# Depthwise convolution gate: six buffers of x moved whole, with a ring of three gated pairs

**Profiler page.** The page is one execution under the profiler, slowest core; times in us unless marked ns, Lnnn a source line. Parts: engine busy times, 40 slices in busy tenths (PEclk is TensorE's granted clock), DMA queues, the critical chain, the costliest instruction groups (busy, mean ns, idle before and its releaser), DMA issues.

```text
span 1003.8 us, 32329 instructions
## 1 busy us (share of the span) xinstructions
PE 944.1 (94%) x13824; PEld 613.9 (61%) x13824; DVE 932.1 (93%) x1989; ACT 659.8 (66%) x1186; POOL 803.8 (80%) x388
## 2 busy tenths in 40 slices
PE   0799999999999999999999999999999999999996
PEld 0466565666656655665665666565566666666675
DVE  5899989999999999999999999999999999999963
ACT  2666766766866766775665866766866766776770
POOL 0288888888888888887888888888888888888887
PEclk9999999999999999999999999999999999999998
DMA  9699999999999999999999999999999999999754
GB/s 352 257 339 369 356 357 375 391 394 372 385 382 382 374 375 371 382 379 378 367 354 376 374 386 388 369 368 378 368 382 384 378 392 380 384 377 380 294 206 199
DMA packets 60623, 362.73 MB, mean 361 GB/s; under 512 B 7104, under 2 KB 11328, under 8 KB 60480
## 3 DMA queue, kind: packets, MB, share of 16 engines
q1 hardware_dynamic: 60480, 360.67, 94.1%
HBM read 184.49 MB, written 176.16 MB: 359 GB/s over the span
## 4 chain that ended last, share of the span: by engine, by line
DVE 54%; DMA 27%; issue 7%; POOL 6%; PE 4%; SPq 0%; POOLq 0%; DVEq 0%; ACT 0%
DVE moments L228 26%; DVE t L284 23%; DMA x<-x_in 15%; DMA out<-x 12%; POOL x L464 6%; PE conv L380 4%; DVE moments L247 1%; DVE scratch L261 1%; DVE scratch L266 1%; DVE rstd L271 1%; DVE rstd_raw L257 1%; DVE scratch L239 1%; DVE offset L239 0%; PE averages L347 0%; DVE square_sum L252 0%
## 5 line engine op out<-in xcount | busy, mean ns | idle before, releaser
L464 POOL TENSOR_TENSOR x<-x,t 128x896 f32<-128x896 f32 x384 | 803.6, 2100 | 195.5 <-DVE t L284 194.9
L380 PE MATMUL conv<-g,weights 64*64 64x448 f32 (+1 forms) x12288 | 938.7, 450 | 15.4 <-DVE t L284 12.4
L380 PEld LDWEIGHTS conv<-g,weights 64*64 64x64 f32 x12288 | 581.1, 133 | 316.0 <-issue 191.0
L199 ACT ACTIVATE g<-x,shift,rstd 128x336 f32<-128x336 f32 x1024 | 581.5, 663 | 221.1 <-DVE t L284 218.7
L228 DVE BATCH_NORM_STATS2 moments<-x 128x6 f32<-128x336 f32 x1024 | 453.3, 496 | 24.2 <-DMA x<-x_in 23.1
L284 DVE SCALAR_TENSOR_TENSOR t<-conv,bias_plus_one,g 128x896 f32<-128x896 f32 x384 | 436.7, 1137 | 18.2 <-PE conv L380 17.9
L347 PEld LDWEIGHTS averages<-moments,matrices 64*64 64x64 f32 x1024 | 49.9, 136 | 39.0 <-issue 19.1
L192 ACT ACTIVATE std<-averages,eps 128x16 f32<-128x16 f32 x64 | 17.5, 273 | 85.1 <-PE averages L347 85.1
L347 PE MATMUL averages<-moments,matrices 64*64 64x16 f32 x1024 | 46.1, 204 | 27.4 <-DVE moments L228 27.3
L186 ACT ACTIVATE weights<-taps,tap_scale 128x504 f32<-128x504 f32 x96 | 61.4, 704 | 0.0
L347 PEld LDWEIGHTS averages<-square_sum,matrices 64*64 64x64 f32 x512 | 31.7, 134 | 26.9 <-DVE square_sum L252 22.6
(11 more groups left out here) (10 smaller groups left out, 5.9 us busy)
## 6 DMA issues: line engine op xcount, KB each, us to landing
x<-x_in SPq DMA_DIRECT2D x192, 896.0 KB, 7.7
out<-x SPq DMA_DIRECT2D x192, 896.0 KB, 7.2
taps<-taps_in SPq DMA_DIRECT2D x32, 252.0 KB, 8.0
matrices<-matrices_in SPq DMA_DIRECT2D x1, 64.0 KB, 4.2
masks<-masks_in SPq DMA_DIRECT2D x1, 1.5 KB, 4.0
alpha<-alpha_in SPq DMA_DIRECT2D x1, 0.5 KB, 4.1
bias<-bias_in SPq DMA_DIRECT2D x1, 0.5 KB, 5.4
```

What stands on the lines that cost most here:

```text
L199: last = nc.scalar.activation(g[:, u % G_SLOTS, :, b, 1:1 + PATCHES], x[:, u % X_SLOTS, :, b, :], ACT.Identity, scale=rstd[:, u % 2, b:b + ...
L380: return nc.tensor.matmul(conv[pair % PSUM_PAIRS][into * HALF:(into + 1) * HALF, j, :, first:last], weights[inputs, u // UNITS_PER_GROUP % ...
L464: nc.gpsimd.tensor_tensor(xp, xp, tp, ALU.add).then_inc(pair_added, 1)
```

**Starting point.**

| | before |
|---|---|
| median of 3 runs | 1005.0 us |
| profiled execution, its own time | 1005.59 us |
| its span | 1003.8 us |
| PE busy | 944.1 us (94%) |
| DVE busy | 932.1 us (93%) |
| POOL busy | 803.8 us (80%) |
| ACT busy | 659.8 us (66%) |
| DMA rate over the span | 361 GB/s |
| queue of x, out and taps, share of 16 engines | 94.1% |
| chain of waits, by engine | DVE 54%, DMA 27%, issue 7%, POOL 6%, PE 4% |
| granted PE clock | 0.997 |

**Reference program.**

```python
def _gn(v, G=32, eps=1e-5):              # mean and variance over H, W and 3 channels
    ...
    return ((g - m) / jnp.sqrt(s + eps)).reshape(v.shape)

def _L0_conv_ref(x, kernel, alpha, bias):   # kernel: 5 x 5 taps per channel
    conv = lax.conv_general_dilated(x, kernel[:, :, None, :], (1, 1), 'SAME',
                                    dimension_numbers=('NHWC', 'HWIO', 'NHWC'), feature_group_count=96)
    gate = conv * alpha[0, 0] + bias[0, 0]
    return gate * x + x

x = x + _L0_conv_ref(_gn(x), kernel, alpha, bias)
```

**Patch.** Each unit is loaded and stored by one transfer of 2.75 MB, with one semaphore per slot; only the last unit is stored in three parts. x has six slots in place of five, t three in place of four. In DRAM the layout is the same, seen as one row of 21.5 KB per partition and unit.

```diff
-CHUNKS = 3
-CHUNK_JOBS = JOBS // CHUNKS
-CHUNK_PAIRS = CHUNK_JOBS // 2
+LAST_STORES = 3
-X_SLOTS = 5
+X_SLOTS = 6
-T_SLOTS = 4
+T_SLOTS = 3
...
-            def load(u, c):
+            def load(u):
                 slot, visit = u % X_SLOTS, u // X_SLOTS
                 if visit:
-                    sp.wait_ge(x_stored[slot][c], visit * 16)
...
+                    sp.wait_ge(x_stored[slot], visit * 16)
+                sp.dma_start(x[:, slot].rearrange("p n b j -> p (n b j)"),
+                             x_in[u]).then_inc(x_loaded[slot], 16)
+
+            def store(u):
+                sp.wait_ge(pair_added, (u + 1) * PAIRS)
+                sp.dma_start(out[u], x[:, u % X_SLOTS].rearrange("p n b j -> p (n b j)")
+                             ).then_inc(x_stored[u % X_SLOTS], 16)
+
+            def store_part(u, c):
+                sp.wait_ge(pair_added, u * PAIRS + (c + 1) * PAIRS // LAST_STORES)
...
-            load(0, 0)
+            load(0)
             sp.dma_start(matrices[:], matrices_in).then_inc(constants_loaded, 16)
...
             load_taps(0)
             for u in range(1, X_SLOTS):
-                for c in range(CHUNKS):
-                    load(u, c)
+                load(u)
                 if u == 1:
                     load_taps(1)
-            for u in range(UNITS):
-                ahead = u + X_SLOTS - 1
-                more = u >= 1 and ahead < UNITS
-                if u >= 1:
-                    store(u - 1, 1)
-                if more:
-                    load(ahead, 0)
-                if u >= 1:
-                    store(u - 1, 2)
-                if more:
-                    load(ahead, 1)
-                if u % 2 == 1 and u // 2 + 2 < GROUPS:
+            for u in range(UNITS - 1):
+                store(u)
+                if u + X_SLOTS < UNITS:
+                    load(u + X_SLOTS)
+                if u % 2 == 0 and u // 2 + 2 < GROUPS:
                     load_taps(u // 2 + 2)
-                store(u, 0)
-                if more:
-                    load(ahead, 2)
-            store(UNITS - 1, 1)
-            store(UNITS - 1, 2)
+            for c in range(LAST_STORES):
+                store_part(UNITS - 1, c)
...
-                        for c in range(CHUNKS):
-                            dve.wait_ge(x_loaded[slot][c], (u // X_SLOTS + 1) * 16)
+                        dve.wait_ge(x_loaded[slot], (u // X_SLOTS + 1) * 16)
```

More of the change, by code:

```diff
@@ L91, in build @@
         newton_a, newton_b = scratch[:, 1, 0:UNIT_IMAGES], scratch[:, 2, 0:UNIT_IMAGES]
-        x_loaded = [[sem(f"x_loaded{s}_{c}") for c in range(CHUNKS)] for s in range(X_SLOTS)]
-        x_stored = [[sem(f"x_stored{s}_{c}") for c in range(CHUNKS)] for s in range(X_SLOTS)]
+        x_loaded = [sem(f"x_loaded{s}") for s in range(X_SLOTS)]
+        x_stored = [sem(f"x_stored{s}") for s in range(X_SLOTS)]
+        ends_stored = [sem(f"ends_stored{c}") for c in range(LAST_STORES)]
         taps_loaded = [sem(f"taps_loaded{s}") for s in range(W_SLOTS)]
@@ L117, in _ @@
         def _(sp):
-            def load(u, c):
+            def load(u):
                 slot, visit = u % X_SLOTS, u // X_SLOTS
                 if visit:
-                    sp.wait_ge(x_stored[slot][c], visit * 16)
[L122 to L132, removed]
+                    sp.wait_ge(x_stored[slot], visit * 16)
[7 more added lines that the diff above has]
+                sp.wait_ge(pair_added, u * PAIRS + (c + 1) * PAIRS // LAST_STORES)
+                size = JOBS // LAST_STORES
+                sp.dma_start(out[u, :, c * size * JOB:(c + 1) * size * JOB],
+                             x[:, u % X_SLOTS, c * size:(c + 1) * size].rearrange("p n b j -> p (n b j)")
+                             ).then_inc(ends_stored[c], 16)
             def load_taps(group):
@@ L144, in _ @@
             sp.dma_start(bias[:], bias_in.to_broadcast([P, 1])).then_inc(constants_loaded, 16)
-            load(0, 1)
-            load(0, 2)
             load_taps(0)
             for u in range(1, X_SLOTS):
-                for c in range(CHUNKS):
-                    load(u, c)
+                load(u)
                 if u == 1:
                     load_taps(1)
-            for u in range(UNITS):
-                ahead = u + X_SLOTS - 1
-                more = u >= 1 and ahead < UNITS
-                if u >= 1:
-                    store(u - 1, 1)
-                if more:
-                    load(ahead, 0)
-                if u >= 1:
-                    store(u - 1, 2)
-                if more:
-                    load(ahead, 1)
-                if u % 2 == 1 and u // 2 + 2 < GROUPS:
-                    load_taps(u // 2 + 2)
-                store(u, 0)
-                if more:
-                    load(ahead, 2)
-            store(UNITS - 1, 1)
-            store(UNITS - 1, 2)
+            for u in range(UNITS - 1):
[3 more added lines that the diff above has]
+                if u % 2 == 0 and u // 2 + 2 < GROUPS:
+                    load_taps(u // 2 + 2)
+            for c in range(LAST_STORES):
+                store_part(UNITS - 1, c)
             for slot in range(X_SLOTS):
-                visits = (UNITS - slot + X_SLOTS - 1) // X_SLOTS
-                for c in range(CHUNKS):
-                    sp.wait_ge(x_stored[slot][c], visits * 16)
+                visits = (UNITS - 1 - slot + X_SLOTS - 1) // X_SLOTS
+                sp.wait_ge(x_stored[slot], visits * 16)
+            for c in range(LAST_STORES):
+                sp.wait_ge(ends_stored[c], 16)
         @block.scalar
@@ L502, in _lay_out_x @@
                 result[:, :, half * HALF + k, job] = a.transpose(3, 0, 1, 2)
-    return result.reshape(UNITS, P, CHUNKS, CHUNK_JOBS * JOB)
+    return result.reshape(UNITS, P, JOBS * JOB)
 def _lay_out_taps(kernel):
@@ L579 @@
            for n, a in arrays.items()]
-    shape = (UNITS, P, CHUNKS, CHUNK_JOBS * JOB)
+    shape = (UNITS, P, JOBS * JOB)
     out = nc.dram_tensor("out", shape, mybir.dt.float32, kind="ExternalOutput").ap()
```

**After the run.** New time over old: 1.1664, so slower.

The changed kernel takes 1172.05 us (median of 6 runs, 1167.76 to 1177.51) against 1007.15 us before (1001.43 to 1012.38): a ratio of 1.1664, 95% interval 1.1621 to 1.1708. It is slower by 165 us.

A forecast was written before the change was run, and what follows sets the result against it. Two limits at once, DMA engines (busy 0.99) and PE (293.1 of 300 us); traffic plus a 2 us gap makes a unit 16.2 us against 14.98, 58 x 1.2 = 70 less 13 adds 57: 1062 us, 8 in 10 between 1003 and 1108.

The forecast's parts named there:

- the direction and the mechanism: Queue before each load: waits for the newest store with nothing behind it, DMA engines drain; slower by over 1%, chance 0.79.
- the sum for one unit: One unit's load, store and taps: traffic plus gap, 15.5 to 16.9 us, likeliest 16.2, against 14.98 before.
- The traffic: A unit's 5.63 MB of x, out and taps: 13.5 us at 418 GB/s, 14.9 us at 379.
- The gap: DMA engines empty once per unit, from the last byte of the store to the first of the load: 2 us.
- The bound of 2.5 us: Limit put on the gap from the kernel's first 15 us, where the DMA share was 0.83.
- 13 us of lead: Time a load can lose before it is late, wanted two units (30 us) after the unit's end; taken off 70 us.
- the ring of three: Three gated pairs between gates and additions: costs little, as an addition takes 2.10 us and a pair 2.5 us.
- The way to the other side: Transfers near 418 GB/s both ways, gap under 1.5 us, no late loads: about 988 us; faster by over 1% had 0.11.
- the 23.1 us of late loads: Time DVE lost to late loads in the kernel before; deeper buffers would take it away if the forecast failed.

**Why the prediction was wrong, and where it was right.**

**The main cause.** Each load waits for the store issued just before it, and nothing is queued behind that store. Once per unit the 16 DMA engines run dry: an engine is idle for 2.9 us of a unit on average (DMA share 0.84 for 0.99), and in the unit looked at all 16 were empty together for 1.3 us. As the kernel already needed them for 0.99 of its time, the unit grew from 14.98 to 18.05 us, 2.7 of the 3.07 us as idle time. With the changed kernel's own transfers and buffers, but each load waiting for the store of one unit earlier, the kernel took 1050.8 us in place of 1172.1, and the queue's waits for stores before loads, 964.6 us before that edit, were gone. When the stores also went out in thirds and the load was issued after the second third, it took 1001.5 us, not to be told from the kernel before (ratio 0.9981, 0.9949 to 1.0013).

**Right: the direction and the mechanism.** The prediction said slower, with 0.79, because the queue would wait for the newest store with nothing behind it. The queue waited 58 times and 964.6 us for just that, and from 200 to 800 us only 1.1 us for any engine.

**Wrong: the size of a unit.** The step that failed is the sum for one unit. The forecast was 16.2 us, made of 14.2 us of traffic (half way between 418 and 379 GB/s) and a gap of 2 us; the range reached to 16.9. Measured were 18.05 us, of which an engine spent 15.1 moving and 2.9 idle on average. Both terms were off by 0.9 us. The traffic: long transfers were expected to move faster than chunks. They do, 435 and 439 GB/s within a load and within a store, but between the two lie 3.5 us at 274 GB/s, a change-over for which the sum had no term, and over the whole stretch from 200 to 500 us the engines moved 374 GB/s while busy. With both transfers of a unit made to run alone, 14.2 us of a unit were spent moving, but then an engine was idle for 4.2 us of it, and the kernel took 1191.2 us (one run). The gap: the forecast took it from the last byte of the store to the first of the load, and that time was 1.3 us in the unit looked at, less than the 2 us forecast. What it put at nothing is that the 16 engines don't finish together; with that, 2.9 us of each engine's time are lost in a unit. The bound of 2.5 us came from the start of the kernel, which holds the start of the first load and not the end of any transfer.

The Trainium skill, "DMA: Bandwidth & Descriptors", section "Anatomy of one DMA — SWDGE (gpsimd) path", gives about 2.0 us of fixed cost for a transfer, most of it the confirmation of the last write. It describes transfers issued by another engine than here. The trace has 1.3 us here between the last packet of a store and the first of the next load, about 0.3 us of it up to the landing and 1.0 us from the issue of the load on. So it doesn't agree: the sum is smaller, and the landing is not most of it.

**Right: the way that the sum was put together.** It was 58 loads times the growth of a unit, less 13 us of lead. With the measured unit, 58 x (18.05 - 14.98) - 13 = 165 us, and 165 us were measured. The first three intervals between stores, 14.6, 14.6 and 16.7 us, are where lead was spent, but together they are only 8 us short of three units of 18.05. The other 5 us of the 13 no row shows, so that the agreement to the microsecond is in part luck.

**Right: the ring of three.** The forecast said that it costs little, and DVE waited for POOL in none of the kernels with it. With three gated pairs and six slots, in chunks and with older stores to wait for, the kernel took 992.7 us.

**Not seen: the taps.** The queue issues them behind the load, so they come late too: ACT waited 28 times and 233.1 us for them, before only for the first set, and PE stood still as many times, 100.6 us in all. That set no pace, as the queue hardly waited for an engine, but PE's granted clock was lower behind such a pause (0.50, the level of 1.2 GHz, from 524 to 526 us), and 0.948 over the whole kernel.

**Not seen: that deeper buffers can cost by themselves.** The way to the other side counted on them to take away the 23.1 us of late loads. With six slots and three gated pairs alone, chunks and order as before, the kernel took 1047.4 us and DVE's waits for loads rose to 63.7 us; with each load waiting for a store one unit older it took 992.7. So a loss of 42 us needs no whole transfers; whether it is a part of the 165 us is not shown. In both cases the queue stops at a store that was issued a short while ago; with chunks two transfers are behind it, with whole transfers none. Why five slots, whose loads wait for a store just as recent in the order of issue, escape that is not shown: there the queue waited mostly for the additions (488.0 us against 332.4), in the six-slot kernel mostly for stores (138.9 against 684.1).

**What to carry to other kernels.**

Where the DMA engines are busy nearly all the time, look at what the issuing queue waits for just before each load: if it is the newest store, with nothing queued behind it, the engines can drain each time, as they did here, and a bigger transfer or one more buffer didn't help. The length of the waits alone doesn't tell: a kernel whose queue waited 359.0 us for stores, with two thirds of a unit's store behind each, kept its engines busy and lost nothing, and one with a third of a load and a third of a store behind each lost 42 us; no run tells what sets these two apart. Here a spare buffer was better spent on waiting for an older store than on loading further ahead: with the same six slots that made 992.7 us out of 1047.4. Fewer and larger transfers saved nothing here (whole loads in the right order took as long as chunks, 1001.5 us): they can't when the issues aren't what the queue spends its time on, and a large store starts later and holds its buffer longer.

**What the runs showed of the hardware that was not expected.**

- A transfer of 64 partitions with rows of 21.5 KB moved at 210 GB/s in a stretch of loads alone, and one of 128 partitions at 429, at the same DMA share of 1.01. The share of busy DMA engines says nothing of their rate.
- A load of 2.75 MB and the store behind it moved at 435 and 439 GB/s, but for 3.5 us between them at 274, at a DMA share of 0.95. No run tells why. With every transfer made to run alone there is no such change-over, and the kernel with two drains a unit was only 19 us slower than that with one.
- The 16 engines didn't finish a store together (from 534.4 to 535.9 us in the one looked at): all of them were empty for 1.3 us, but an engine lost 2.9 us in a unit on average.
- Six slots in chunks ran at 353 GB/s and 0.99 DMA share while the queue waited for recent stores, and at 381 GB/s and 1.00 when it didn't. No run tells how the share stays at 0.99 when less is moved.
- PE's granted clock fell to 0.93 from 200 to 500 us in the changed kernel, where late taps hold PE up every second unit (one pause was 3.6 us, and the granted clock 0.50, the level of 1.2 GHz, from 524 to 526 us). It was 1.00 in that stretch in the kernels with whole loads and no wait for the newest store, PE busy for 282.5 of 300 us in the slowest of them.
